# Graph attention stage: outputs share a bank with the values, affinities are computed two units ahead, row sums move to the feed-forward stage

**Profile.** One profiled execution on the slowest core, in us unless ns is written; L12 is line 12 of the kernel. 1 busy time (PEld: TensorE's weight loads), 2 busy tenths in 40 slices (PEclk: granted clock), 3 DMA queues, 4 the chain that ended last, 5 costly groups with the idle time before them and its releaser, 6 DMA issues.

```text
span 729.7 us, 17172 instructions
## 1 busy us (share of the span) xinstructions
PE 653.6 (90%) x5496; PEld 565.5 (77%) x5496; DVE 468.7 (64%) x1010; ACT 477.3 (65%) x1709; POOL 337.3 (46%) x390
## 2 busy tenths in 40 slices
PE   5799999999999999999999985899889898988983
PEld 4588888888888888888888874899667777777763
DVE  5556665765666666666576554576467677868672
ACT  4786787797797787778779772688435444444531
POOL 1344444444445335444544344466526465555643
PEclk9999999999999999999999999899889999999996
DMA  7202022112102202202201211134111111111001
GB/s 232 71 20 56 14 54 53 28 39 53 51 17 53 58 10 57 57 10 58 53 25 36 54 43 37 59 108 124 59 42 30 53 36 58 39 48 43 30 15 30
DMA packets 57757, 36.77 MB, mean 50 GB/s; under 512 B 15536, under 2 KB 54480, under 8 KB 57728
## 3 DMA queue, kind: packets, MB, share of 16 engines
q1 hardware_dynamic: 54480, 27.80, 14.1%
q0 software_dynamic: 3248, 8.61, 3.8%
HBM read 30.05 MB, written 6.34 MB: 50 GB/s over the span
## 4 chain that ended last, share of the span: by engine, by line
PE 65%; DVE 14%; ACT 12%; issue 6%; DMA 1%; POOL 1%; DVEq 0%; SPq 0%; ACTq 0%; POOLq 0%
PE banks L570 9%; PE banks L559 7%; PE banks L585 7%; ACT p L697 7%; PE banks L1509 6%; PE banks L532 5%; PE banks L533 4%; PE banks L534 4%; PE banks L1072 4%; PE banks L1520 4%; DVE g_w L1701 3%; DVE g_w_max L1699 3%; ACT g_w L1612 3%; DVE banks L1690 2%; PE banks L543 2%
## 5 line engine op out<-in xcount | busy, mean ns | idle before, releaser
L482 POOL TENSOR_TENSOR p<-p,p_rsum 128x512 f32<-128x512 f32 x128 | 130.5, 1040 | 128.2 <-DVE p_rsum L798 128.2
L697 ACT ACTIVATE p<-banks,neg_max 128x128 f32<-128x128 f32 x512 | 182.4, 393 | 0.0
L675 ACT ACTIVATE wide<-banks 128x512 f32<-128x512 f32 x128 | 78.4, 612 | 72.9 <-PE banks L534 70.5
L697 ACT ACTIVATION_READ_ACCUMULATOR p<-banks,neg_max 128x1 f32 x512 | 120.3, 235 | 0.0
L809 DVE COPY oT<-banks 128x512 f32<-128x512 f32 x64 | 44.1, 689 | 77.0 <-PE banks L585 77.0
L791 DVE TENSOR_REDUCE neg_max<-banks 128x8 f32<-128x1024 f32 x64 | 77.5, 1212 | 18.1 <-PE banks L559 16.7
L570 PE MATMUL banks<-ident,p 128*128 128x128 f32 x512 | 74.5, 279 | 15.8 <-DVE oT L809 15.8
L532 PE MATMUL banks<-xT_hi,w_qkv_hi 128*128 128x256 f32 x256 | 83.4, 326 | 3.8 <-DVE w_qkv_lo L196 2.5
L559 PE MATMUL banks<-wide 64*128 64x128 f32 x1024 | 74.4, 285 | 0.3 <-ACT wide L675 0.2
L570 PEld LDWEIGHTS banks<-ident,p 128*128 128x128 f32 x512 | 55.7, 140 | 24.4 <-issue 17.8
L533 PE MATMUL banks<-xT_lo,w_qkv_hi 128*128 128x256 f32 x256 | 73.3, 286 | 0.0
(11 more groups left out here) (147 smaller groups left out, 1468.1 us busy)
## 6 DMA issues: line engine op xcount, KB each, us to landing
early<-in_mask SPq DMA_DIRECT2D x16, 220.0 KB
early<-in_mask SPq DMA_DIRECT2D x80, 44.0 KB
x_in<-in_x SPq DMA_DIRECT2D x16, 128.0 KB, 2.1
x_gb<-in_x SPq DMA_DIRECT2D x16, 128.0 KB, 2.2
gate_msa<-rows_scratch SPq DMA_DIRECT2D x16, 128.0 KB, 3.1
gate_b_out<-rows_scratch SPq DMA_DIRECT2D x16, 128.0 KB, 3.5
f_x_in<-x_scratch SPq DMA_DIRECT2D x16, 128.0 KB, 2.4
f_x_res<-x_scratch POOLq DMA_DIRECT2D x16, 128.0 KB, 2.8
```

Of the source, the lines that this page charges most:

```text
L482: pool.tensor_tensor(p[:, par, heads, :], p[:, par, heads, :], p_rsum[:, par, heads].unsqueeze(2).broadcast_to([128, 4, T]), ALU.mult).the ...
L675: act.activation(dst, proj_ps[k % 2], ACT.Copy).then_inc(proj_saved[k % 2], 1)
L697: act.activation(p[:, par, m, :], s_ps[par][:, e, j, :], ACT.Exp, bias=neg_max[:, par, 4 * e + j:4 * e + j + 1], accum_out=p_sum[:, par, m ...
```

**Timings so far.**

- time, median of 3 runs: 730.18 us (729.4 to 735.07)
- time of the profiled execution: 731.24 us
- its span in the trace: 729.7 us
- busy: TensorE, weight loads: 653.6 us (90%), 565.5 us (77%)
- busy: VectorE, ScalarE, GpSimd: 468.7 us (64%), 477.3 us (65%), 337.3 us (46%)
- mean granted TensorE clock: 0.961

**Reference program.**

```python
def _gat_attention(self_feat, cond_adj, label_bias, Wq, bq, Wk, bk, Wout, bout):   # H = 16 heads of dh = 8
    kv = self_feat[:, :ng]                                     # ng = 20
    qh = (self_feat @ Wq.T + bq).reshape(B, N, H, dh)
    kh = (kv @ Wk.T + bk).reshape(B, ng, H, dh)
    aff = jnp.einsum('bnhd,bmhd->bnhm', qh, kh) * (1.0 / np.sqrt(dh))
    mask = cond_adj[:, :, None, :] > 0
    aff = jnp.where(mask, aff, NEG) + label_bias[:, :, None, :]
    w = jax.nn.softmax(aff, axis=-1)
    out_t = jnp.einsum('bnhm,bmf->bnhf', w, kv)
    out = jnp.einsum('bnhf,hgf->bnhg', out_t, Wout) + bout.reshape(H, F // H)
    return out.reshape(B, N, F)

def _L1_cond_ref(v, q, adj, W_self, b_self, w_bias, b_bias, Wq, bq, Wk, bk, Wout, bout):
    adj_f = adj.astype(jnp.float32)
    exp_v = v
    row_zero = exp_v.sum(-1) == 0
    q_exp = jnp.where(row_zero[..., None], 0.0, q[:, None, :])
    self_feat = jnp.concatenate([exp_v, q_exp], axis=-1) @ W_self.T + b_self
    output = self_feat
    for d in range(2):
        A = adj_f if d == 0 else jnp.swapaxes(adj_f, 1, 2)
        A = A[:, :, :NONGT, :]
        output = output + _gat_attention(self_feat, A.sum(-1), A @ w_bias + b_bias,
                                         Wq[d], bq[d], Wk[d], bk[d], Wout[d], bout[d])
    return exp_v + jax.nn.relu(output)

def reference(x, cond_1024, mask_BxSxSx11_ik0, ...):           # x: 32 x 128 x 128
    x = _L0_cond_ref(x, cond_1024[:, None, :], ...)            # x + g * attention, then x + g * feed-forward
    x = _L1_cond_ref(x, cond_1024, mask_BxSxSx11_ik0, ...)
    return x
```

**Patch.** The outputs of a unit no longer lie over its affinities but take turns with the values in the second half of bank 3; the keys go into free columns of bank 2, and the transposed x, self features, their transpose and queries take turns in the first half of bank 3. An affinity therefore waits for the subtraction two units back (`shifted`) instead of the saved output (`o_ready`), and stands behind the weight transposes of the unit two before it. Keys, queries and block keys are made one pair earlier. The row sums of x are taken in the feed-forward stage, from x2 as it is produced, and the self features are saved in one step with the query term; b_self is added by ScalarE when the transposed copy is saved, and into the constant of the outputs. The stores of y and the loads of the residual move from GpSimd's queue to the sync engine's.

```diff
+        def sum_rows(s):
+            at = bass.ds(s.n * 2, 2) if not isinstance(s.n, int) else slice(2 * s.n, 2 * s.n + 2)
+            dve.wait_ge(x2_ready, s.n + 1)
+            dve.reduce_sum(g.row_sums[:, at], x2[:, s.par], AX.X).then_inc(g.rows_summed, 1)
...
-    out_ps = [g.bank[n][:, 0:2 * GH * GW].rearrange("p (d h v) -> p d h v", d=2, h=GH) for n in range(2)]
     wT_ps = [g.bank[2][:, 512 * n:512 * n + GCH * T] for n in range(2)]
-    misc_ps = [g.bank[3][:, 512 * (1 - n):512 * (1 - n) + 512] for n in range(2)]
+    k_ps = g.bank[2][:, GCH * T:GCH * T + 2 * BM]
+    turns_ps = g.bank[3][:, 0:512]
+    vo_ps = g.bank[3][:, 512:1024]
+    v_ps = vo_ps[0:KC, 0:2 * GH * GD].rearrange("p (d h v) -> p d h v", d=2, h=GH)
+    out_ps = vo_ps[:, 0:2 * GH * GW].rearrange("p (d h v) -> p d h v", d=2, h=GH)
...
+        dve.tensor_tensor(b_gsum[:], b_gsum[:], g.b_self[:], ALU.add).then_inc(consts_set, 1)
...
+            if more(s, -1):
+                store(step_from(s, -1))
+                if more(s, 1):
+                    load_res(step_from(s, 1))
...
-            if more(s, 1):
-                block_keys(step_from(s, 1), 0)
-                block_keys(step_from(s, 1), 1)
             if more(s, -1):
                 sum_outputs(step_from(s, -1))
             if more(s, 1):
                 add_output_bias(step_from(s, 1))
-            if more(s, -1):
-                store(step_from(s, -1))
-                if more(s, 1):
-                    load_res(step_from(s, 1))
+            if more(s, 2):
+                block_keys(step_from(s, 2), 0)
+                block_keys(step_from(s, 2), 1)
...
         def keys(s):
-            wait_saved(pe, s, SELFT)
-            bank, full = wait_free(pe, s, K)
+            pe.wait_ge(selfT_saved, s.n + 1)
+            zero_wait(pe, wT_saved[0], unit_count(step_from(s, -2), 1))
...
         def values(s, b):
             pe.wait_ge(kv6_ready, s.n + 1)
-            bank, full = wait_free(pe, s, V[b])
-            pe.matmul(bank[0:KC, 0:2 * GH * GD], kvT6[:, b].rearrange("p h m -> p (h m)"),
-                      g.gout_w[:].rearrange("p d v -> p (d v)"), start=True, stop=True).then_inc(full, 1)
+            zero_wait(pe, o_ready, unit_count(s, b) - 1)
+            pe.matmul(v_ps.rearrange("p d h v -> p (d h v)"), kvT6[:, s.par, b].rearrange("p h m -> p (h m)"),
+                      g.gout_w[:].rearrange("p d v -> p (d v)"), start=True, stop=True).then_inc(v_full, 1)
         def affinity(s, b):
             if b == 0:
-                wait_saved(pe, s, Q)
+                pe.wait_ge(q_saved, s.n + 1)
             pe.wait_ge(k_block_ready, unit_count(s, b))
-            zero_wait(pe, o_ready, unit_count(s, b) - 2)
+            zero_wait(pe, shifted, unit_count(s, b) - 2)
             for d in range(2):
...
+            if b == 0 and more(s, 1):
+                pe.wait_ge(k_saved, s.n + 2)
...
         def body(s):
             here, nxt, second = more(s, 0), more(s, 1), more(s, 2)
-            if nxt:
-                keys(step_from(s, 1))
             if here:
                 turn_w(s, 0)
-                affinity(s, 1)
-            if nxt:
-                queries(step_from(s, 1))
-            if second:
-                turn_x(step_from(s, 2))
+                values(s, 0)
+            if nxt:
+                affinity(step_from(s, 1), 0)
+            if second and not at(s, -2):
+                self_features(step_from(s, 2))
             if here:
                 weights_v(s, 0)
-            if nxt:
-                values(step_from(s, 1), 0)
-            if second:
-                self_features(step_from(s, 2))
+            if second and not at(s, -2):
+                turn_self(step_from(s, 2))
             if here:
                 turn_w(s, 1)
-            if nxt:
-                affinity(step_from(s, 1), 0)
-                values(step_from(s, 1), 1)
+            if more(s, 3):
+                turn_x(step_from(s, 3))
+            if here:
+                values(s, 1)
+            if nxt:
+                affinity(step_from(s, 1), 1)
             if second:
-                turn_self(step_from(s, 2))
+                keys(step_from(s, 2))
+                queries(step_from(s, 2))
             if here:
                 weights_v(s, 1)
...
         def save_selfT(s):
-            src, saved = wait_full(act, s, SELFT)
-            act.activation(selfT[:].rearrange("p b t -> p (b t)"), src[:, 0:2 * T], ACT.Copy).then_inc(saved, 1)
+            act.wait_ge(selfT_full, s.n + 1)
+            zero_wait(act, kv6_ready, s.n)
+            act.activation(selfT[:].rearrange("p b t -> p (b t)"), turns_ps[:, 0:2 * T], ACT.Identity,
+                           bias=g.b_selfT[:]).then_inc(selfT_saved, 1)
...
             here, nxt, second = more(s, 0), more(s, 1), more(s, 2)
-            if nxt:
-                save_k(step_from(s, 1))
             if here:
                 save_wT(s, 0)
-            if nxt:
-                copy_keys(step_from(s, 1))
-            if nxt:
-                save_q(step_from(s, 1))
-            if second:
-                save_xT(step_from(s, 2))
-            if here:
                 weights(s, 1)
+            if second and not at(s, -2):
+                save_selfT(step_from(s, 2))
             if here:
                 save_wT(s, 1)
+            if more(s, 3):
+                save_xT(step_from(s, 3))
+            if nxt:
+                weights(step_from(s, 1), 0)
             if second:
-                save_selfT(step_from(s, 2))
-            if nxt:
-                weights(step_from(s, 1), 0)
+                save_k(step_from(s, 2))
+                save_q(step_from(s, 2))
+                copy_keys(step_from(s, 2))
...
         def find_nonzero(s):
-            dve.wait_ge(summed, s.n + 1)
-            dve.tensor_scalar(nonzero[:], row_sum[:], 0.0, None, ALU.not_equal).then_inc(nonzero_ready, 1)
-        def add_self_terms(s):
+            at = bass.ds(s.n * 2, 2) if not isinstance(s.n, int) else slice(2 * s.n, 2 * s.n + 2)
+            dve.wait_ge(g.rows_summed, s.n + 1)
+            dve.tensor_scalar(nonzero[:], g.row_sums[:, at], 0.0, None, ALU.not_equal).then_inc(nonzero_ready, 1)
+        def save_self(s):
             dve.wait_ge(nonzero_ready, s.n + 1)
             dve.wait_ge(q_row_loaded[s.par], s.half * 16 + 16)
+            zero_wait(dve, self_b_ready, s.n - 1)
+            dve.wait_ge(self_full, s.n + 1)
             for b in range(2):
-                dve.scalar_tensor_tensor(out=self_add[:, b, :], in0=q_row[:, s.par, b, :],
-                                         scalar=nonzero[:, b:b + 1], in1=g.b_self[:], op0=ALU.mult,
-                                         op1=ALU.add).then_inc(self_add_ready, 1)
-        def save_self(s):
-            dve.wait_ge(self_add_ready, s.n * 2 + 2)
-            zero_wait(dve, self_b_ready, s.n - 1)
-            src, saved = wait_full(dve, s, SELF)
-            dve.tensor_tensor(self_nat[:, s.par], src[:, 0:2 * D].rearrange("p (b f) -> p b f", b=2), self_add[:],
-                              ALU.add).then_inc(saved, 1)
+                last = dve.scalar_tensor_tensor(out=self_nat[:, s.par, b, :], in0=q_row[:, s.par, b, :],
+                                                scalar=nonzero[:, b:b + 1], in1=turns_ps[:, b * D:b * D + D],
+                                                op0=ALU.mult, op1=ALU.add)
+            last.then_inc(self_saved, 1)
...
             here, nxt, second = more(s, 0), more(s, 1), more(s, 2)
+            if here:
+                add_bias(s, 1)
             if more(s, -1):
                 invert_sums(step_from(s, -1), 1)
                 save_out(step_from(s, -1), 1)
             if here:
-                add_bias(s, 1)
+                row_max(s, 1)
+                save_v(s, 0)
                 shift_scores(s, 1)
-            if second:
-                sum_rows(step_from(s, 2))
+            if second and not at(s, -2):
+                save_self(step_from(s, 2))
+            if nxt:
+                add_bias(step_from(s, 1), 0)
             if here:
                 invert_sums(s, 0)
-            if nxt:
-                save_v(step_from(s, 1), 0)
-            if second:
-                find_nonzero(step_from(s, 2))
+                save_out(s, 0)
+            if nxt:
+                row_max(step_from(s, 1), 0)
             if here:
-                save_out(s, 0)
-            if second:
-                add_self_terms(step_from(s, 2))
-                save_self(step_from(s, 2))
-            if nxt:
-                add_bias(step_from(s, 1), 0)
-                save_v(step_from(s, 1), 1)
+                save_v(s, 1)
+            if nxt:
                 shift_scores(step_from(s, 1), 0)
             if more(s, -1):
                 finish(step_from(s, -1))
+            if more(s, 3):
+                find_nonzero(step_from(s, 3))
```

More of the change, by code:

```diff
@@ L56, in zero_wait @@
         eng.wait_ge(s, value)
-KEPT = 11
+KEPT = 12
 def setup_phase(nc, g, a, ctx):
@@ L1209, in body @@
```

(83 more changed lines are left out.)

72 lines of the change are left out of this document (33 added, 39 removed).

**Outcome.** Change in run time: -4.8%.

The changed kernel takes 696.84 us (median of 4 runs, 694.55 to 698.33) against 730.99 us (median of 4 runs) of the kernel before on the same chip. The ratio is 0.952, 95% interval 0.9487 to 0.9553: 34 us less, where 20 were forecast. The span of the profiled execution falls from 729.7 to 693.9 us.

The account below looks back on a forecast made before the run. TensorE was taken to bound the graph stage at 10.4 us per pair instead of 11.8, 22 us less; with 2 us charged for row sums, 730 - 22 + 2 = 710 us, range 700 to 722.

Parts of the forecast that it names:

- 20 were forecast: Whole kernel: 730 us, less 22 in the graph stage, plus 2 for row sums, gives 710 us.
- the ring would stop binding: Graph stage: with affinities two units ahead, the ring through three engines spans two units and no longer sets 5.92 us.
- TensorE would set the pace: Graph stage: TensorE is the limit left, 9.9 us per pair at full clock, against VectorE's about 8.1.
- its clock would come back to full: Graph stage: TensorE's granted clock of 0.97 and 0.91 taken as 1.0, its work 9.9 instead of 10.5 us per pair.
- TensorE's work per pair, taken as 9.9 us: Graph stage: 89% busy of 11.8 us gives 10.5 us per pair, about 9.9 at a clock of 1.0.
- The waits that are left, taken as half a microsecond: Graph stage, per pair: values matmuls wait for VectorE to divide and save outputs in the shared bank, some 0.5 us.
- 10.4: Graph stage: forecast time per pair, TensorE's 9.9 us and some half a microsecond of waits, against 11.8 before.
- The first and the last pair were counted like the others: Graph stage: the gain per pair, 11.8 - 10.4, was multiplied by 15.5, giving 22 us less.
- The row sums were charged 2 us in the feed-forward stage: Feed-forward stage: row sums add 16 x 0.41 = 6.6 us of VectorE beside busy TensorE; 2 us charged.
- VectorE's and GpSimd's lighter load: Graph stage: VectorE falls from 9.0 to about 8.1 us per pair, no gain counted; GpSimd's stores and loads unmentioned.
- The end of the run was left out of the sum: After the last bias: no term; the sum held only 22 us less in pairs and 2 us more for row sums.
- the strongest way to a slower kernel: Graph stage: shared-bank ring at 6.0 us per unit costs 3 us; with row sums on path 739 us; slower, 0.04.

Follow-up runs that it names:

- two of the experiments: Changed kernel with stores and loads issued by GpSimd again: together with VectorE's parts put back 711.69 us, alone 706.33 us.

**Why the prediction missed: the right cause, TensorE's work too large, and parts of the gain left out.**

In the graph stage a pair of sequences is two units, and a unit passes affinity, softmax and weights times values. The main cause of the measured 34 us is that each unit no longer waits for its own affinities. Before, affinity, bias, maximum, subtraction, exponential and transposes formed a ring of about 5.9 us per unit, and no engine was full. With the affinities two units ahead a unit takes 4.81 us, and 31 steps give 34.3 us. In the changed kernel with the affinities put back to one unit ahead, and VectorE's order with them, a unit takes 6.30 us and the kernel 743.9 us. That is more than the whole gain, so the parts of the change work on each other and their shares do not add up to 34 us. That the ring would stop binding, that TensorE would set the pace and that its clock would come back to full was forecast, and all three are in the trace: TensorE is busy 97% of the time at a granted clock of 1.00.

**TensorE's work per pair, taken as 9.9 us, is 9.1 us.** This is the first step that failed, and the largest. The prediction multiplied a busy share of 89% by the mean pair time of 11.8 us and scaled by the granted clock. Both factors were too high. The 40 us that gave the share held 118 + 107 = 225 matmul records, and a pair has about 64 (131 in 20 us at 9.81 us per pair), so they held 3.5 pairs, not the 3.4 that 11.8 us gives: the stretch was denser than the mean. And a busy share overstates work where there are waits, even at full clock: after the change it gives 97% of 9.81, or 9.5 us per pair. In the kernel before, a pair at full clock showed 9.59 us busy (602.10 to 613.30), already less than the 9.9. With six filler transposes per unit in the changed kernel, which left TensorE no wait at all, a pair took 10.41 us, 1.32 of it fillers: 9.09 us of own work. The back-to-back pieces of TensorE in the chain of waits add up to the same: affinities 1.08, transposes of weights 0.66, weights times values 1.26 and values 0.43, twice each, and queries 0.94, self features 0.45, keys 0.37, transposes of x and of self features 0.22 and 0.25, once each. The chain of the kernel before already had several of these next to its waits (0.66, 1.09, 1.26, 0.44 at full clock).

**The waits that are left, taken as half a microsecond, are 0.7 us per pair.** The mechanism was right: the values matmul waits until VectorE has divided and saved the outputs. TensorE stands idle for 0.32 us there, and its next piece takes 0.66 instead of 0.43 us: 0.55 us at the shared bank, as forecast. 9.81 less 9.09 is 0.72, and the rest of that was not followed. Together the two sizes make 9.8 us per pair in the loop instead of 10.4, or 9 us in the run.

**The first and the last pair were counted like the others.** By the starts of the bias addition the pairs take 9.81 to 9.98 us, but the first one 7.85 (its two biases start 2.75 us apart) and the last 8.8. So the mean is 2 x 4.81 = 9.62 us, another 3 us less in the run.

**The clock was worth more than a scale factor.** Filler transposes in the kernel before took it from 731 to 722 us, in spite of 21 us of added work: the granted clock rose from 0.94 to 1.00, and a unit fell from 5.92 to 5.65 us. So at least (5.92 - 5.65) x 31 = 8 us of the old stage, a quarter of the gain, were not the ring itself but what its waits did to TensorE's clock. The old trace says the same without fillers: pairs at a granted clock of 1.00 took 11.1 to 11.3 us, pairs at 0.86 took 12.1 to 12.6. The prediction had the cost of the clock in TensorE's work, but not in the ring that set the time before.

**The row sums were charged 2 us in the feed-forward stage; nothing shows there.** The 16 results of that stage span 55.3 us after the change and 55.6 before. TensorE is busy 20.00 of 20 us from 500 to 520 us, and VectorE's 0.41 us per pair lie beside it. The first bias of the graph stage starts 0.9 us later, but so does the first of those 16 results, by 1.3 us.

**VectorE's and GpSimd's lighter load was given no gain of its own.** The prediction took 0.83 us per pair off VectorE's busy time, called TensorE the limit and left it there; the stores and loads it did not mention. With the row sums and the separate save of self features back, the changed kernel takes 705.7 us instead of 696.8; with only the stores and loads back on GpSimd it takes 706.3. These two costs overlap: in the loop they are 10.3 and 4.7 us alone and 11.2 together. VectorE is busy 79% of the loop after the change, and still its order counts: whatever stands ahead of the save of outputs delays the values matmul and with it TensorE. The self-feature operation, moreover, took 669 ns (median) when it was put back, where the merged one takes 344. On GpSimd two DMA issues of 0.75 and 0.72 us per pair then stood ahead of the block keys, and an affinity waited for those.

**The end of the run was left out of the sum.** From the last bias to the end it is 14.1 us instead of 16.5. The final store, issued by the sync engine, needs 2.9 us from the last y to the end of the span; issued by GpSimd it needs 6.0. The misses add up: 9 us in the pairs of the loop, 3 in its first and last pair, 1 at its start, 2.4 at its end, together about the 16 us between the 20 forecast and the 35.8 of the spans. Moving the stores and making VectorE's work lighter are inside these terms and not beside them.

The forecast of the strongest way to a slower kernel was a ring through the shared bank. A ring with that bank in it exists: with the affinities one unit ahead, the save of the values waits behind bias and maximum, and a unit takes 6.30 us, 0.4 more than in the kernel before. With two units of distance the bank costs 0.55 us per pair.

**What to carry to other kernels.**

To forecast what an engine can do once its waits are gone, add up the back-to-back pieces of the chain of waits at full clock for one iteration; a busy share of a stretch with waits overstates the work, and a stretch of few iterations has to be counted in instructions, not in mean periods. When a change takes waits from TensorE, its clock gives back something of its own, and fillers in the old kernel measure how much. When the new arrangement makes TensorE wait for one particular operation of another engine, look at all that stands ahead of it in that engine's order: there a microsecond counts, though the engine has 20% to spare.

**What the runs showed of the hardware.**

- One 128x128 operation of VectorE with two SBUF inputs (the self terms) took 341 ns (median) in the kernel before. Put back into the changed order it took 669 ns, and 780 ns with GpSimd's DMA issues back as well. What counts is whether a GpSimd addition runs when it starts: in the kernel before, 7 of 32 started so, took 505 to 772 ns and ended 0.15 us after the addition, and the other 25 took 334 to 352 ns. The merged operation, with one input from PSUM, takes 344 ns, and at most 349. The page "SBUF — State Buffer" of the Trainium skill, under "SBUF: two separate sides", says that the two engines take turns on one pair of ports, held for a whole instruction, where a VectorE operation has two SBUF inputs and the GpSimd operation reads SBUF. The numbers agree with it: VectorE's operation ends shortly after GpSimd's, and the merged one is not lengthened beside one. No run moved GpSimd's additions away.
- The last store of 128 KB: 6.0 us from the last y to the end of the span when GpSimd issues it, in the kernel before as in two of the experiments (729.7 - 723.75, 711.4 - 705.42), 2.9 us when the sync engine does. What the 3.1 us consist of was not followed.
- Fillers made this kernel faster: 21 us of useless transposes took 9 us off, and the granted clock of the stage rose from 0.94 to 1.00.
